# Two images' convolution taps rounded at an earlier place in ScalarE's queue, and two products moved up in TensorE's

## The edit

The rounding of the outer taps of images 1 and 2 (four instructions of ScalarE) moves from the first step of `conv 0`, where it stood behind the rounding of a transformed input of image 0, to the place right behind the last exponentials of level 2. In TensorE's queue the first query-key product of the last level stands 8 products of `conv 0` earlier, and the second one 2 products of `conv 1` earlier; the products that they pass follow behind them. Every other step keeps its place, and no instruction is added or removed.

```diff
-pv1 2 1 1 D, pv1 2 1 2 D, pv1 2 1 0 D, pv1 2 1 3 D, pv1 2 1 4 D, pv1 2 0 3 D, pv1 2 0 2 D, conv 0 42, qk 3 0 A,
-conv 0 12, conv 1 8, qk 3 1 B, vT1 3 0 D, conv 1 10, max1 3 0 A, es1 3 0, max1 3 1 B, es1 3 1, vT1 3 1 D, ws1,
+pv1 2 1 1 D, pv1 2 1 2 D, pv1 2 1 0 D, pv1 2 1 3 D, pv1 2 1 4 D, pv1 2 0 3 D, pv1 2 0 2 D, conv 0 34, qk 3 0 A,
+conv 0 20, conv 1 6, qk 3 1 B, vT1 3 0 D, conv 1 12, max1 3 0 A, es1 3 0, max1 3 1 B, es1 3 1, vT1 3 1 D, ws1,
@@ ScalarE
                 elif step[0] == "st1":
                     exps1(*step[1:])
+                    if step == of_level("st1", 2)[-1]:
+                        for n in (1, 2):
+                            round_taps(n)
@@ ScalarE
                 elif step[0] == "conv" and step[1] < 2:
                     which = step[1]
-                    if not any(done):
-                        for n in (1, 2):
-                            round_taps(n)
```

## The program it belongs to

```python
def _L2_conv_ref(x, ...):                       # "the second level" of the diff's index 2
    energy = einsum('bmi,bmj->bij', q, k)       # q, k: 16 rows from x
    y = einsum('bcj,bij->bci', v, softmax(energy))
    return alpha[0] * y + x

def _L3_conv_ref(x, ...):                       # the last level, index 3
    xs = bn_relu(conv2d(x, w_sam, 1), ...)      # 3x3 convolution, computed directly
    xs = sam(xs, w_qk, w_v, gamma_sam)          # attention over the points, q and k of 16 rows
    xc = bn_relu(conv2d(x, w_cam, 1), ...)      # 3x3 convolution of the same x
    xc = cam(xc, gamma_cam)                     # attention over the channels
    return conv2d(concatenate([xs, xc], 1), w_out, 1)   # 3x3 convolution of two images
```

## Where the time went without the edit

| what | value |
|---|---|
| median of 2 runs (lowest, highest) | 116.63 us (116.5, 116.76) |
| the profiled execution's own time, its span | 115.31 us, 113.5 us |
| spans of the 8 cores | 111.1 to 113.5 us |
| busy share of the span: TensorE, VectorE, ScalarE, GpSimd | 88%, 64%, 53%, 51% |
| direct convolution (L1386) on TensorE | 65.11 to 73.48 us, without a gap except for the first query-key product |
| first and second query-key product of the last level | start 71.14 and 75.97 us |
| relu of the second half (L776), rounding of the second queries and keys (L740) on ScalarE | 0.57 us, 0.59 us |
| GpSimd's two transformed inputs of image 0 (L477) | from 73.45 us, 1.41 us together |
| first stacks of the last level (L985) on VectorE | from 76.32 us |
| second stacks (L985) on VectorE, both | 79.81 to 80.76 us |
| granted TensorE clock, 40 slices of 2.84 us | 0.9 or more; 0.7, 0.5, 0.5 in the 29th to 31st (79.5 to 87.9 us) |
| TensorE's busy share in the 27th to 29th slice (73.8 to 82.3 us) | 0.5, 0.7, 0.4 |

### Profiler output for the unedited kernel

How to read it: one execution, slowest core, us unless ns; L and a number is a source line. 1 busy time by engine, 2 the same in 40 slices (tenths; PEclk the granted TensorE clock), 3 DMA queues, 4 the chain that set the end, 5 groups by cost and what they waited for, 6 DMA issues and landing times.

```text
span 113.5 us, 1885 instructions; the slowest of 8 cores (111.1 to 113.5 us)
## 1 busy us (share of the span) xinstructions
PE 100.1 (88%) x630; PEld 73.8 (65%) x630; DVE 72.2 (64%) x169; ACT 59.8 (53%) x120; POOL 57.7 (51%) x60
## 2 busy tenths in 40 slices
PE   6998997879989999997889999957499799999980
PEld 2464454667765565575548799935589677779970
DVE  6562564979988726378975290089785711789960
ACT  4283248998998874045967009234085737160410
POOL 8980020599990455059999504999790000514100
PEclk9999999999999999999999999999755999999999
DMA  3579995335100000000000000000000000000003
GB/s 67 151 112 192 299 289 192 90 90 118 26 3 0 6 0 0 0 0 6 0 0 0 0 0 3 6 0 0 0 0 0 0 0 0 6 3 0 0 0 104
DMA packets 3225, 5.00 MB, mean 44 GB/s; under 512 B 1424, under 2 KB 2064, under 8 KB 3216
## 3 DMA queue, kind: packets, MB, share of 16 engines
q1 hardware_dynamic: 2928, 4.57, 16.0%
q10 hardware_dynamic: 288, 0.31, 0.9%
HBM read 3.70 MB, written 0.29 MB: 35 GB/s over the span
## 4 chain that ended last, share of the span: by engine, by line
PE 51%; DMA 13%; ACT 12%; DVE 10%; issue 5%; POOL 5%; SPq 2%; DVEq 0%; POOLq 0%; ACTq 0%
DMA conv_f<-conv_w 9%; PE ps_D L1475 8%; PE ps_C L1409 7%; PE ps_A L1156 6%; PE ps_D L1156 6%; PE ps_B L1156 5%; PE ps_D L1409 4%; POOL wino_l L611 3%; PE ps_C L1156 3%; DMA probs<-x 3%; PE ps_C L1312 3%; ACT wino_l L692 2%; PE ps_B L1312 2%; DVE k_stack L1055 2%; PE ps_C L1330 1%
## 5 line engine op out<-in xcount | busy, mean ns | idle before, releaser
L793 ACT ACTIVATE q_stack<-probs 128x312 fp32r<-128x312 f32 x8 | 3.7, 464 | 15.5 <-DVE probs L477 12.9
L1475 PE MATMUL ps_D<-probs,vT 128*128 128x256 f32 (+1 forms) x40 | 11.2, 410 | 0.7 <-ACT probs L765 0.7
L1055 DVE TENSOR_TENSOR k_stack<-probs,q_stack 128x312 fp32r<-128x312 f32 x10 | 7.3, 746 | 6.4 <-POOL probs L477 6.2
L611 POOL TENSOR_TENSOR wino_l<-conv_f,wino_h 128x384 fp32r<-128x384 f32 x6 | 6.0, 1008 | 6.3 <-ACT wino_h L670 5.5
L1475 PEld LDWEIGHTS ps_D<-probs,vT 128*128 128x128 f32 x40 | 7.0, 189 | 2.7 <-ACT probs L765 1.3
L573 POOL TENSOR_TENSOR q_stack<-pair_sums,qk_parts 32x576 fp32r<-32x576 f32 x4 | 5.6, 1409 | 5.6 <-ACT pair_sums L702 5.4
L477 POOL TENSOR_TENSOR probs<-sam_f 128x312 f32<-128x312 f32 x2 | 2.0, 998 | 12.7 <-DVE sam_f L1040 12.7
L504 POOL TENSOR_TENSOR pair_sums<-probs 128x576 f32<-128x576 f32 x3 | 4.7, 1581 | 5.7 <-ACT probs L729 5.6
L601 POOL TENSOR_TENSOR wino_h<-pair_sums,conv_f 128x384 fp32r<-128x384 f32 x6 | 6.4, 1067 | 0.2
L1156 PE MATMUL ps_A<-ones 128*128 128x512 bf16 x15 | 5.5, 530 | 1.1 <-DVE minus_half L865 1.1
L602 POOL TENSOR_TENSOR pair_sums<-pair_sums,conv_f 128x384 f32<-128x384 f32 x6 | 6.3, 1043 | 0.0
(11 more groups left out here) (315 smaller groups left out, 287.9 us busy)
## 6 DMA issues: line engine op xcount, KB each, us to landing
conv_f<-conv_w SPq DMA_DIRECT2D x4, 576.0 KB, 11.1
k_stack<-qk_parts SPq DMA_DIRECT2D x12, 72.0 KB, 2.1
wts<-weights SPq DMA_DIRECT2D x1, 461.0 KB, 7.0
probs<-x SPq DMA_DIRECT2D x1, 288.0 KB, 3.8
out<-probs SPq DMA_DIRECT2D x2, 144.0 KB, 2.1
wts<-weights ACTq DMA_DIRECT2D x1, 208.5 KB, 3.9
wts<-weights SPq DMA_DIRECT2D x1, 128.0 KB, 2.4
wts<-weights SPq DMA_DIRECT2D x2, 64.0 KB, 4.3
```

Source lines behind the costliest of these rows:

```text
L611: g.tensor_tensor(wino_l[:, n, i], whole, wino_h[:, n, i].bitcast(F32), ALU.subtract)\
L1055: v.tensor_tensor(wino_in_l[n][i], wino_in[n][:, i], wino_in_h[n][i].bitcast(F32), ALU.subtract)\
L1475: ins = mm(y_cols(n, cols.start, cols.stop), vT1[:, j, :], probs1[:, j, cols], start=products[0] == ("pv1", n, g, j), stop=products[-1] == ...
```

## Timing with the edit

Faster: a run takes 3.2% less time than it did.

The changed kernel takes 112.87 us (median of 11 runs) against 116.51 us before (median of 10 runs on the same chip): 0.968 of before, with a 95% interval of 0.961 to 0.975. The forecast was 112.5 us with a range of 111.2 to 114.1 us.

What follows compares the result with a forecast made beforehand. The prediction took a chain across four engines, with ScalarE's late rounding of the taps in it, to bound the stretch. An earlier score product (3.3 us) plus the clock (0.8) made 4.1 us, so 112.5 us, range 111.2 to 114.1.

Steps and rivals of the forecast that it cites:

- this chain: Stretch before the first score product: ScalarE rounds taps late, GpSimd idles 5.53 us, VectorE 6.24, TensorE 0.97 and 2.10.
- TensorE's direct convolution, unbroken, still ends at 73.5: TensorE before the relu and 6 Winograd products: direct convolution runs without a break and ends at 73.5 us, as before.
- 3.3 us from TensorE's waits in front of the first score product: First score product moves from 80.90 to 77.6 us, losing idle 0.97, 2.10 and about 0.2 us.
- GpSimd and VectorE slowing each other: GpSimd overlaps VectorE's residual and stacks: stacks only near 79.5, clock falls, 115.2 us; chance of within 2% 0.10.
- the 2.7 us of that case: The not-faster case, late stacks and a fallen clock, leaves 115.2 us where the forecast was 112.5.
- of some 2 us I count 0.8: TensorE's clock after the thinly filled stretch should stay up, saving 0.8 of some 2 us; softmax steps hold TensorE back.
- the 1.2 us that the forecast took off: Part of the clock's some 2 us not counted, as ScalarE's and VectorE's softmax steps hold TensorE back; 0.8 counted.
- 3.3 + 0.8 = 4.1: Whole kernel: 3.3 us from the earlier first score product plus 0.8 us from the clock, giving 112.5 us.

## Review

### Why the prediction was right in the whole, and wrong in two of its terms

- **The main cause is the place of the taps' rounding.** ScalarE rounded the taps of images 1 and 2 behind a wait for a transformed input, so GpSimd stood 5.53 us for them, VectorE 6.24 us for GpSimd, and TensorE for VectorE. With the rounding alone moved (both query-key products at their old places) the kernel took 0.9635 of before (111.27 us, interval 0.956 to 0.971); with the two products alone moved it took 1.000 of before (115.97 us, 0.995 to 1.005). The forecast named this chain and its direction, and 112.5 us against the measured 112.87 us is near.

- **The step that failed: "TensorE's direct convolution, unbroken, still ends at 73.5".** The forecast took 3.3 us from TensorE's waits in front of the first score product; the change gave 1.95 us there, counted from VectorE's first residual (the step at which the second level's attention is added up). TensorE's convolution was broken by a new wait of 1.52 us. The chain to it: GpSimd's remainders now run while VectorE does the residual, VectorE's subtractions (L1037) took 1.07 and 1.30 us in place of 0.48 and 0.43 and its transformed inputs (L477) 1.01 in place of 0.48; ScalarE's queue has the rounding of the second of these inputs in front of the relu, so the relu began 6.51 us after the residual where it began 70.48 - 65.66 = 4.82 us after it with GpSimd kept silent (the remainders of image 1 all but left out, two of GpSimd's transformed inputs held back); and the query-key product, moved 8 places up, reached it 1.5 us too early. With GpSimd silent, these steps of VectorE were back at 0.43 to 0.48 us, TensorE did not wait, and the score product came 12.82 us after the residual in place of 14.48. With the contention left in and the two products at their old places the wait was 0.40 us and the score product came at 13.16 us: 3.27 us earlier than before, which is the term that the forecast had worked out, but for another kernel. So neither cost much alone, as the late relu without the early products left the score product at 13.16 us and the early products without the late relu at 12.82; together they put it at 14.48. Putting both products back gains 1.3 us. Of this, 1.1 us goes to the 8-place move (14.48 to 13.41 us with only the first product back) and 0.25 us to the 2-place move.

- The forecast did name GpSimd and VectorE slowing each other, as its way to a result that is not faster, but with a late stack and a falling clock at its end. The slowing came, but it did its harm by another road, through ScalarE's queue. It put the first score product 1.66 us later than with GpSimd silent (14.48 and 12.82 us), the clock stayed up, and the measured time is 0.4 us above the forecast, not the 2.7 us of that case.

- **The term that was too small: the clock, "of some 2 us I count 0.8".** On the profiled core before, TensorE was busy for only 4.63 of the 7.90 us from 73.0 to 80.9 us, and the clock then went from its upper level (2.4 GHz) to its lower one (1.2 GHz) for some microseconds (0.57 on average from 80 to 88 us). After the change it stayed at 1.00, and the stretch from the first score product to the first product for the exponentials took 6.54 in place of 8.00 us, 1.46 us less. That this is the clock and not the shorter chain is shown by the kernel before with 13 dummy products put into TensorE's waits: no wait ended earlier, the score product stayed at 16.42 us, and that stretch took 6.61 us and the whole kernel 0.987 of before (0.979 to 0.995). The forecast's reason was sound: the softmax steps of VectorE and ScalarE do swallow a part. At the upper level TensorE works 5.42 us in a stretch of 6.54, so it stands for 1.1 us, near the 1.2 us that the forecast took off. What was too small is the fall itself: TensorE's busy time there had been 7.98 us, 2.56 us more and not some 2. Nor did the fall cost the same on every core: on three of the eight cores of the kernel before the clock averaged 0.74 to 0.75 in this stretch, TensorE was busy for 6.66 to 6.79 us, and nearly all of the fall was swallowed (6.68 to 6.81 us, 0.3 us at most above the 6.54 of the changed kernel).

- The sum is 1.95 + 1.46 = 3.41 us on the profiled cores up to the exponentials' product, and 116.51 - 112.87 = 3.64 us in the medians, where the forecast had 3.3 + 0.8 = 4.1. One term was 1.35 us too large and the other 0.66 us too small, so part of the near hit is luck, two errors against each other.

### What to carry to other kernels

Work of an in-order engine that needs nothing belongs in front of its next wait, not behind it: 1.75 us of rounding, done 2.4 us before VectorE's residual and not 4.0 us after its start, shortened a chain over three other engines by 3.3 us where nothing else was changed. A product moved up in a full queue bought nothing here (1.000 of before), as what it waits for came no earlier, and in the changed kernel it cost time; check on the new schedule, not the old one, when its operand is there. Gaps of TensorE are to be priced twice, as the wait and as the clock that can fall after it, less the time in which TensorE would stand anyway; dummy products in the gap measure the second part by itself.

### What the runs showed of the hardware

Subtractions of VectorE with both operands in SBUF slowed beside GpSimd from 0.43 to 1.30 us (128 x 264 elements) and from 0.48 to 1.07 us (128 x 312), while its steps of the same shapes that read one operand from PSUM (L1033) took 0.48 to 0.55 us with GpSimd at work or silent. GpSimd was slowed as well: a pair of remainders took 2.24 in place of 2.00 us.

The Trainium skill states this in the page "SBUF — State Buffer", section "SBUF: two separate sides": VectorE and GpSimd contend for one pair of ports, an exclusive lock held for a whole instruction, which VectorE needs when it has two inputs in SBUF and GpSimd reads SBUF. The trace agrees: the L1037 that began with a remainder of GpSimd at 69.03 us ended 0.29 us after it (70.33 and 70.04), where it takes 0.43 us alone.

How late the relu is depends on how the two engines happen to lie: on one core of the changed kernel the residual itself came later against GpSimd's work. There the last remainder ended at 67.80 us, as the second subtraction began at 67.76; that subtraction kept its 0.43 us, TensorE waited 0.58 us and the score product came at 13.53 us, where the other seven had 14.48 to 14.54.
